# Prefix layer norm in single tiles, and wv split and used by halves, in an eight-core attention and feed-forward block

**Profiler page.** One profiled execution on the slowest core, in us unless ns is written; L12 is line 12 of the kernel. 1 busy time (PEld: TensorE's weight loads), 2 busy tenths in 40 slices (PEclk: granted clock), 3 DMA queues, 4 the chain that ended last, 5 costly groups with the idle time before them and its releaser, 6 DMA issues.

```text
span 76.2 us, 1410 instructions; the slowest of 8 cores (75.0 to 76.2 us)
## 1 busy us (share of the span) xinstructions
PE 70.0 (92%) x506; PEld 58.4 (77%) x506; DVE 51.5 (68%) x124; ACT 42.6 (56%) x100; POOL 26.6 (35%) x47
## 2 busy tenths in 40 slices
PE   4995999999998899999999999999999999989930
PEld 4994797869884788998989996889996686587700
DVE  0744586997799999899751988479997692230550
ACT  5020543868829799998930007998338468556000
POOL 5604358444049009950000001985023206900000
PEclk9999999999999999999999999999999999999999
DMA  0897989999830000000000000000000000000052
GB/s 1 192 136 143 206 329 376 307 232 216 182 114 0 0 4 0 0 4 9 0 0 0 0 0 0 0 9 0 0 0 0 0 0 4 9 0 0 0 184 91
DMA packets 3143, 5.24 MB, mean 69 GB/s; under 512 B 496, under 2 KB 1920, under 8 KB 3136
## 3 DMA queue, kind: packets, MB, share of 16 engines
q1 hardware_dynamic: 2960, 5.11, 26.0%
q10 hardware_dynamic: 176, 0.03, 0.4%
HBM read 4.62 MB, written 0.52 MB: 68 GB/s over the span
## 4 chain that ended last, share of the span: by engine, by line
PE 77%; DVE 5%; DMA 5%; POOL 5%; issue 2%; ACT 1%; SPq 0%; POOLq 0%
PE bank L708 6%; DMA x_pre<-x_pre_dram 5%; PE bank L868 5%; PE bank L710 5%; PE bank L709 5%; PE bank L908 5%; PE bank L955 4%; PE bank L826 4%; PE bank L775 4%; POOL wv_lo L267 4%; PE bank L968 3%; PE bank L945 3%; PE bank L721 3%; PE bank L878 3%; PE bank L730 3%; PE bank L844 3%
## 5 line engine op out<-in xcount | busy, mean ns | idle before, releaser
L968 PE MATMUL bank<-zeros 128*128 128x128 f32 x54 | 8.5, 321 | 1.1 <-POOL zeros L248 1.1
L968 PEld LDWEIGHTS bank<-zeros 128*128 128x128 f32 x54 | 8.0, 233 | 1.4 <-POOL zeros L248 1.1
L364 ACT ACTIVATE sq<-bank 128x128 f32<-128x128 f32 x16 | 4.2, 292 | 7.5 <-PE bank L878 7.4
L631 DVE SCALAR_TENSOR_TENSOR gate<-bank,rrms,gate 128x128 f32<-128x128 f32 x16 | 4.5, 344 | 1.9 <-POOL rrms L311 1.3
L309 POOL TENSOR_TENSOR meansq<-ssq,eps_sum 128x4 f32<-128x4 f32 x4 | 0.8, 200 | 14.2 <-ACT sq L364 14.2
L315 POOL TENSOR_TENSOR rstd<-var,neg_half 128x1 f32<-128x1 f32 x4 | 2.3, 571 | 8.6 <-DVE var L647 8.6
L609 DVE COPY_PREDICATED probs<-causal,bank 128x512 f32<-128x512 uint32 x4 | 2.7, 736 | 3.0 <-PE bank L868 2.5
L945 PE MATMUL bank<-lowT_own,v_hi 128*128 128x256 f32 x16 | 4.1, 294 | 0.3 <-DVE lowT_own L657 0.3
L908 PE MATMUL bank<-wo,wg 128*128 128x256 f32 x16 | 4.2, 386 | 0.0
L267 POOL TENSOR_TENSOR wv_lo<-wv,wv_hi 128x1024 fp32r<-128x1024 f32 x1 | 2.8, 2761 | 4.1 <-DVE after L515 4.1
L311 POOL TENSOR_TENSOR rrms<-meansq,neg_half 128x4 f32<-128x4 f32 x4 | 4.0, 1008 | 0.3
(11 more groups left out here) (182 smaller groups left out, 207.9 us busy)
## 6 DMA issues: line engine op xcount, KB each, us to landing
x_pre<-x_pre_dram SPq DMA_DIRECT2D x4, 128.0 KB, 4.4
x_own<-x_own_dram SPq DMA_DIRECT2D x2, 256.0 KB, 6.6
wv<-wv_dram SPq DMA_DIRECT2D x1, 512.0 KB, 8.2
wg<-wg_dram SPq DMA_DIRECT2D x1, 512.0 KB, 9.5
wo<-wo_dram SPq DMA_DIRECT2D x1, 512.0 KB, 12.2
v<-v_dram SPq DMA_DIRECT2D x1, 512.0 KB, 13.4
out<-x_pre SPq DMA_DIRECT2D x4, 128.0 KB, 2.0
wk<-wk_dram SPq DMA_DIRECT2D x1, 256.0 KB, 7.1
```

What stands on the lines that cost most here:

```text
L364: s = act.activation(sq[:, hh, e], banks[SCORE_BANK[pair][hh]][:, e], ACT.Square, accum_out=ssq[:, j, 2 * m + hh:2 * m + hh + 1])
L631: yj = dve.scalar_tensor_tensor(out=y[:, j, e], in0=banks[SCORE_BANK[pair][hh]][:, i * dv:(i + 1) * dv], scalar=rrms[:, j, 2 * m + hh:2 * ...
L968: mm(banks[WARM_BANK][:, 0:P], zeros[:, :], zeros[:, :], start=True, stop=True)
```

**Old kernel.**

| what | value |
|---|---|
| median time of 3 runs | 77.94 us (77.47 to 78.26) |
| the profiled execution's own time | 77.95 us |
| its span, slowest core (core 4) | 76.2 us |
| spans of the 8 cores | 75.0 to 76.2 us |
| TensorE (PE) busy | 70.0 us, 92% |
| VectorE (DVE) busy | 51.5 us, 68% |
| ScalarE (ACT) busy | 42.6 us, 56% |
| GpSimd (POOL) busy | 26.6 us, 35% |
| chain of waits that ended last | PE 77%, DVE 5%, DMA 5%, POOL 5% |

**Task.**

```python
def _L0_attn_ref(x, Wq, Wk, Wv, Wg, gk_w1, gk_w2, gk_b2, g_norm_w, Wo):   # x is layer-normed
    q, k, v = x @ Wq, x @ Wk, x @ Wv
    gk = jax.nn.log_sigmoid(x @ gk_w1 @ gk_w2 + gk_b2) / GATE_NORM
    ...
    Bcum = jnp.cumsum(gc, axis=3)
    def step(Hst, inp):                    # one chunk of 64 tokens, gated linear attention
        qg, kg = qi * jnp.exp(bi) * scale, ki * jnp.exp(-bi)
        o_inter = jnp.einsum('bhcd,bhde->bhce', qg, Hst)
        A = jnp.einsum('bhtd,bhsd->bhts', qg, kg) * causal
        o_intra = jnp.einsum('bhts,bhse->bhte', A, vi)
        ...
    o_n = o / rms * g_norm_w
    g = (x @ Wg).reshape(B, L, H, dv)
    o = o_n * g * jax.nn.sigmoid(g)
    return o.reshape(B, L, H * dv) @ Wo
...
x = x + _L0_attn_ref(_layernorm(x, axis=-1), ...)     # (4, 1024, 256), 4 heads
x = x + _L0_ffn_ref(_layernorm(x, axis=-1), ...)      # low-rank feed-forward
```

**Modification.** Prefix tiles 2 and 3 go singly through moments, power and transposition: each has its own power on GpSimd, and their transposes go to two banks, taken by ScalarE in two pieces of 128x256. The addition of epsilon moves from GpSimd to VectorE for all prefix and own tiles. The power of own tiles 0 and 1 comes before the w2 subtraction on GpSimd. wv is rounded and subtracted in two halves (128x512), the first rounding before the own low-rank product is taken, the first subtraction before the wait on the scan; each k of a wv product waits for its half. One of the three warm-up matmuls before the second low-rank product is gone.

```diff
--- before.py
+++ after.py
@@ -175,7 +175,9 @@
 
 
         WARM_BANK, W2_BANK = 7, 6
-        XT_BANKS = ((5, 6), (0, 1))
+        XT_PIECES = (((5, 0, 2), (6, 2, 2)), ((0, 0, 2), (1, 2, 1), (5, 3, 1)))
+        XT_BANKS = tuple(tuple(piece[0] for piece in pieces) for pieces in XT_PIECES)
+        HALF = T // 2
         LOW_BANK = (2, 2)
         Z_BANK = ((0, 1), (0, 1))
         KPRE_BANK, K_BANK, Q_BANK = (3, 4), (7, 5), (2, 6)
@@ -207,8 +209,12 @@
 
         def normed_T(g, i):
 
-            n = T // len(XT_BANKS[g])
-            return banks[XT_BANKS[g][i]][:, 0:KC * n].rearrange("p (k t) -> p k t", k=KC), slice(i * n, (i + 1) * n)
+            bank, first, n = XT_PIECES[g][i]
+            return banks[bank][:, 0:KC * n * P].rearrange("p (k t) -> p k t", k=KC), slice(first * P, (first + n) * P)
+
+        def pieces_of_half(g, h):
+
+            return sum(1 for piece in XT_PIECES[g] if piece[1] * P < (h + 1) * HALF)
 
         block = ctx.enter_context(nc.Block())
 
@@ -267,20 +273,25 @@
                 pool.tensor_tensor(flat(split[name][1][:, :, :]), flat(raw[name][:, :, :]),
                                    flat(split[name][0][:, :, :]).bitcast(F32), ALU.subtract).then_inc(lo_of[name], 1)
 
-            def norm_rstd(g, js):
-
-                pool.wait_ge(mv_done[g], js[-1] + 1)
+            def value_weight_lo(k):
+                pool.wait_ge(hi_of["wv"], k + 1)
+                pool.tensor_tensor(split["wv"][1][:, k, :], raw["wv"][:, k, :], split["wv"][0][:, k, :].bitcast(F32), ALU.subtract).then_inc(lo_of["wv"], 1)
+
+            def norm_rstd(g, js, n):
+
                 at = slice(js[0], js[-1] + 1)
-                pool.tensor_tensor(var[g][:, at], mv[g][:, at, 1], eps[:, 0:len(js)], ALU.add).then_inc(var_done[g], 1)
-                pool.wait_ge(var_done[g], js[-1] // 2 + 1)
+                pool.wait_ge(var_done[g], n)
                 pool.tensor_tensor(rstd[g][:, at], var[g][:, at], neg_half[:, at], ALU.pow).then_inc(rstd_done[g], 1)
 
             pool.wait_ge(consts, 2)
             pool.wait_ge(after_zero, 2)
             pool.wait_ge(probs_zero, 1)
-            norm_rstd(PRE, (0, 1))
-            norm_rstd(PRE, (2, 3))
-            pool.wait_ge(rstd_done[PRE], 2)
+            norm_rstd(PRE, (0, 1), 1)
+            norm_rstd(PRE, (2,), 2)
+            norm_rstd(PRE, (3,), 3)
+            norm_rstd(OWN, (0, 1), 1)
+            pool.wait_ge(rstd_done[PRE], 3)
+            pool.wait_ge(rstd_done[OWN], 1)
             pool.wait_ge(xn_done[PRE], NT)
             pool.wait_ge(w2_hi, 1)
             pool.wait_ge(w2_taken, 1)
@@ -288,12 +299,12 @@
                 rows = slice(group * LOW, (group + 1) * LOW)
                 pool.tensor_tensor(w2_split[rows, :], w2[rows, :], w2_split[rows, :].bitcast(F32), ALU.subtract).then_inc(w2_lo, 1)
             pool.wait_ge(w2_lo, GROUPS // 2)
-            norm_rstd(OWN, (0, 1))
-            norm_rstd(OWN, (2, 3))
+            norm_rstd(OWN, (2, 3), 2)
             pool.wait_ge(xn_rest, 2)
             weight_lo("wq")
+            value_weight_lo(0)
             pool.wait_ge(after_done, MC)
-            weight_lo("wv")
+            value_weight_lo(1)
             pool.wait_ge(cum_done, 2 * NT * MC)
             pool.wait_ge(xn_hi, 1)
             pool.tensor_tensor(flat(xn_split[1][:, :, :]), flat(xn[PRE][:, :, :]), flat(xn_split[0][:, :, :]).bitcast(F32),
@@ -391,6 +402,10 @@
                     act.wait_ge(h_ps, 4 * pair + b + 1)
                     act.activation(flat(hT[pair][:, 2 * b:2 * b + 2, :]), banks[H_BANK[b]][:, :], ACT.Gelu_apprx_tanh).then_inc(gelu_done, 1)
 
+            def value_weight_hi(k):
+                act.wait_ge(in_of["wv"], 16)
+                act.activation(split["wv"][0][:, k, :], raw["wv"][:, k, :], ACT.Copy).then_inc(hi_of["wv"], 1)
+
             def weight_hi(name):
                 act.wait_ge(in_of[name], 16)
                 act.activation(flat(split[name][0][:, :, :]), flat(raw[name][:, :, :]), ACT.Copy).then_inc(hi_of[name], 1)
@@ -403,7 +418,7 @@
             act.activation(w2_split[:, :], banks[W2_BANK][:, 0:DK], ACT.Copy).then_inc(w2_hi, 1)
             act.activation(w2[:, :], banks[W2_BANK][:, 0:DK], ACT.Copy).then_inc(w2_taken, 1)
             weight_hi("wk")
-            take_xT(PRE, (1,))
+            take_xT(PRE, (1, 2))
             norm((0, 1))
             take_low(PRE)
             act.activation(norm_scale[:, :], norm_w, ACT.Copy, scale=float(dv) ** 0.5).then_inc(norm_scaled, 1)
@@ -412,8 +427,9 @@
             take_xT(OWN, (1,))
             act.wait_ge(neg_done, 1)
             soft_gates(PRE)
+            value_weight_hi(0)
             take_low(OWN)
-            weight_hi("wv")
+            value_weight_hi(1)
             soft_gates(OWN)
             act.preload_act_table_set("exp_and_others")
             act.wait_ge(after_zero, 1)
@@ -483,6 +499,9 @@
                 for j in js:
                     dve.wait_ge(stats_done[g], j + 1)
                     dve.bn_aggr(mv[g][:, j, :], stats[g][:, j, :]).then_inc(mv_done[g], 1)
+                at = slice(js[0], js[-1] + 1)
+                dve.wait_ge(mv_done[g], js[-1] + 1)
+                dve.tensor_scalar(var[g][:, at], mv[g][:, at, 1], EPS, None, ALU.add).then_inc(var_done[g], 1)
 
             def norm_shift(js, n):
 
@@ -529,10 +548,12 @@
             dve.wait_ge(w1_hi, 1)
             dve.tensor_tensor(w1_split[:, :, 1::2, :], w1.to_broadcast([P, KC, GROUPS, R]), w1_split[:, :, 1::2, :].bitcast(F32), ALU.subtract).then_inc(w1_lo, 1)
             norm(PRE, (0, 1), 1, xn_done[PRE])
-            norm_moments(PRE, (2, 3))
-            norm(PRE, (2, 3), 2, xn_done[PRE])
+            norm_moments(PRE, (2,))
+            norm_moments(PRE, (3,))
+            norm(PRE, (2,), 2, xn_done[PRE])
+            norm(PRE, (3,), 3, xn_done[PRE])
             norm_moments(OWN, (0, 1))
-            rest_xT(PRE, (0, 1))
+            rest_xT(PRE, (0, 1, 2))
             norm_shift((0, 1), 1)
             norm_moments(OWN, (2, 3))
             dve.wait_ge(hi_of["wk"], 1)
@@ -710,22 +731,21 @@
                 return mm(dst, left[1], right[0], start=False, stop=last)
 
             def transpose_tokens(g, js):
-                n = NT // len(XT_BANKS[g])
                 for j in js:
                     if g == OWN and j >= 2:
                         pe.wait_ge(xn_rest, j - 1)
                     else:
                         pe.wait_ge(xn_done[g], j + 1)
+                    bank, first, n = next(piece for piece in XT_PIECES[g] if piece[1] <= j < piece[1] + piece[2])
                     for k in range(KC):
-                        at = (k * n + j % n) * P
-                        t = nc.tensor.transpose(banks[XT_BANKS[g][j // n]][:, at:at + P], xn[g][:, j, k * P:(k + 1) * P], ident[:, :])
-                    if j % n == n - 1:
+                        at = (k * n + j - first) * P
+                        t = nc.tensor.transpose(banks[bank][:, at:at + P], xn[g][:, j, k * P:(k + 1) * P], ident[:, :])
+                    if j == first + n - 1:
                         t.then_inc(xT_ps[g], 1)
 
             def gate_low_part(g, part, h):
 
-                n = T // len(XT_BANKS[g])
-                t = slice(h * n, (h + 1) * n)
+                t = slice(h * HALF, (h + 1) * HALF)
                 for k in range(KC):
                     s = mm(banks[LOW_BANK[g]][:, t], w1_split[:, k, :, :], xT_p[g][part][:, k, t],
                            start=(part == h == k == 0), stop=(part == 1 and k == KC - 1), skip_group_check=True)
@@ -733,12 +753,12 @@
 
             def gate_low_high(g, h):
                 pe.wait_ge(w1_lo, 1)
-                pe.wait_ge(xT_hi[g], h + 1)
+                pe.wait_ge(xT_hi[g], pieces_of_half(g, h))
                 gate_low_part(g, 0, h)
 
             def gate_low_rest(g):
                 pe.wait_ge(xT_lo[g], len(XT_BANKS[g]))
-                for h in range(len(XT_BANKS[g])):
+                for h in range(2):
                     s = gate_low_part(g, 1, h)
                 s.then_inc(low_ps[g], 1)
 
@@ -756,9 +776,8 @@
             def project_T_high_half(name, g, bank, h):
 
                 pe.wait_ge(hi_of[name], 1)
-                pe.wait_ge(xT_hi[g], h + 1)
-                n = T // len(XT_BANKS[g])
-                s = slice(h * n, (h + 1) * n)
+                pe.wait_ge(xT_hi[g], pieces_of_half(g, h))
+                s = slice(h * HALF, (h + 1) * HALF)
                 for m in range(MC):
                     if bank[m] in XT_BANKS[g]:
                         pe.wait_ge(xT_lo[g], XT_BANKS[g].index(bank[m]) + 1)
@@ -799,8 +818,12 @@
 
             def project(name, j, bank, done, ks=range(KC)):
 
-                split_ready(name)
+                if name == "wg":
+                    split_ready(name)
                 for k in ks:
+                    if name == "wv":
+                        pe.wait_ge(hi_of[name], k + 1)
+                        pe.wait_ge(lo_of[name], k + 1)
```

(2 more changed lines are left out.)

**Predicted.** TensorE and what feeds it were taken to set the end in turns; 0.35 us at the front plus 0.56 us for wv, 0.9 us off 77.94 us, gave 77.05 us, range 76.6 to 77.7 us.

**Effect.** New time over old: 0.9887, so faster.

The changed kernel takes 77.08 us (76.79 to 77.22, 4 runs), and the kernel before 77.90 us in 4 runs beside it. The ratio is 0.9887, 95% interval [0.9858, 0.9917]: faster by 1.1%, and 0.03 us from the 77.05 us that were forecast. The profiled execution took 76.79 us; its slowest core (core 2) spans 75.1 us, and its cores 74.0 to 75.1 us.

A forecast was written before the change was run, and what follows sets the result against it.

The forecast's parts named there:

- The wv step: At the first wv product: with wv rounded and subtracted by halves, TensorE's 0.56 us idle until 25.00 us goes.
- The front step: Ahead of and at the prefix transposes: epsilon on VectorE and tiles 2 and 3 taken singly save 0.35 us together.
- the addition of epsilon on VectorE: Ahead of the first transposes: moving it off GpSimd, where it took 0.19 us plus hand-overs, leaves about 0.2 us less.
- The other 0.15 us of the front: Second prefix bank: taken in 128x256 pieces instead of 0.60 us whole, the last is ready some 0.15 us sooner.
- The way to a slower time: ScalarE: first wv rounding precedes the late own low-rank take, gate chain slips, small pieces cost hand-overs: 78.3 us; slower by over 1%: 0.05.

**Why the time was right, and a step of it was not.**

**The main cause.** The gain comes from the first half of wv's subtraction, which GpSimd now does while it was idle ahead of VectorE's scan. With only the wv halves put into the kernel before, the kernel took 76.76 us against 77.73 us, ratio 0.9887 [0.9858, 0.9917], the same as the whole change (77.08 against 77.90 us). With all else of the change and wv whole, it was 77.89 against 77.73 us, ratio 1.0017: nothing gained. The end of the span was some 0.3 us longer in that kernel, by a cause that stays open, so the rest of the change could be worth up to 0.2 us, but not 0.9 us.

**The wv step was right in its mechanism and too small.** It was said that the 0.56 us for which TensorE waited for wv_lo goes, that the first half costs ScalarE at most 0.05 us and that the second ends before TensorE comes to it. So it was: the two halves were ready at 20.62 and 23.64 us, and the first product started at 24.18 us. The prediction put the end of the second half near 23.1 us, which its own numbers don't give: a start at 22.09 us and half of 2.76 us make 23.47 us. The error cost nothing, as 0.5 us of margin was left. But the wait cost more than its idle time. From the wq low product to the first wv product went 1.62 us before and 0.92 us after (mean of 8 cores), 0.70 us less, and the next matmul followed the first by 0.23 us instead of 0.31 us. Together that is 0.78 us where 0.56 us was put down, because the idle leaves out the overlap of two matmuls that is lost and the slow first matmul. All of it was still there at the last result additions, as forecast: on the cores where nothing came late, the stretch from the first transposes to the last result additions was 63.70 us before (2 cores) and 62.92 us with the halves alone (7 cores). In the whole change with both subtractions moved behind the scan, still as halves with a wait for each, most of it was lost (77.46 us against 77.73 us before, ratio 0.9975): the second k of the first product waited 0.48 us and its first matmul again took 0.47 us. In the whole change with the first product made to wait for both halves, nothing was lost (76.63 us against 77.73 us, ratio 0.9872), so it is the place of the first half that counts and not the finer wait.

**The front step was wrong in size, and this made the sum come out.** The prediction put 0.35 us on the front. Of this 0.2 us was for the addition of epsilon on VectorE. With that addition back on GpSimd the kernel lost nothing (76.73 against 77.68 us before, ratio 0.9876). It failed twice. The hand-over that goes was overrated: from the start of the aggregation to the power it is 0.68 us instead of 0.75 us on every core, so 0.07 us. And the prediction read it from core 4, which waited 0.91 us for its first normed tile because its prefix tokens landed late. The first transposes follow 0.56 us behind the start of that tile's normalization where the tile decides, and then by up to 1.07 us later than the warm-ups alone would allow. That was so on 5 of the 8 cores of the same trace, on three of them by 0.05 to 0.27 us only, and in the changed kernel's trace on 3 cores, by at most 0.15 us. On the others the warm-ups set the start, and a normed tile that comes 0.07 us sooner can't be seen.

**The other 0.15 us of the front is in the traces, and the times can't tell it from nothing.** Taking tiles 2 and 3 in two pieces made the stretch from their transposes to the product that waits for them 1.22 us instead of the usual 1.38 us, 0.16 us, as forecast. On the cores where nothing came late this is still there at the last result additions: 62.76 us from the first transposes in the changed kernel (2 cores), against 62.92 us with the halves alone. Yet in time the whole change was no faster than the wv halves alone (both 0.9887), and two variants of the whole change that differ from it only in an idle wait or in the engine of the epsilon came to 0.9872 and 0.9876. So on top of the halves the prefix part gives between nothing and 0.15%, which these intervals can't tell from nothing. On some cores the own tiles come late and may take the gain back: from the first to the second pair of own transposes went 1.37 us on the cores that had no delay and up to 1.80 us on others of the changed kernel's trace, and up to 1.91 us before. What holds those cores was not tried by itself, and neither were the single powers, the earlier own power or the removed warm-up.

**The sum.** 0.35 + 0.56 = 0.9 us was forecast. What the runs show is 0.8 to 0.9 us for wv (0.78 us in the traces, 1.1% in the times) and 0 to 0.15 us for the front. That 77.08 us came so near to the forecast 77.05 us is luck in part: the one error stood against the other.

**What was put on the other side did not come.** The way to a slower time was that the first rounding stands in front of the own low-rank take. In the changed kernel's trace the rounding ran from 18.60 to 19.24 us, 0.64 us and not half of 1.05 us, and the take started at 19.32 us, 0.04 us behind the matmul stretch it waits for (18.82 + 0.46 us by the chain). It was 0.03 to 0.05 us on all 8 cores, before and after, so the half fitted into the gap.

**What to carry to other kernels.**

When an in-order engine stands idle ahead of a wait, cut the work behind that wait and put the part that doesn't need the wait in front of it; what counted here was the place of the first half, and the finer waits of the consumer did nothing. Price a wait of TensorE by the time from the matmul before it to the second matmul behind it, since the first one behind a wait cost 0.24 us more of the chain here. Before a hand-over at the start is given a price, look at the same row on all cores: the slowest core may wait long for its data where others wait little or only for the warm-ups.

**What the runs showed of the hardware.**

The length of the same 17 warm-up matmuls (34 instructions in the trace, two for each) differs from core to core within one execution, and this sets when a core starts its real work if its first normed tile is there by then. These are the rows of cores 0 and 2 of the changed kernel, the shortest and the longest of 8:

```profile
1.06 5.43 PE L991 MATMUL bank<-zeros 128*128 128x128 f32 x34 [1.06 <-POOL zeros L254]
```

```profile
1.06 7.00 PE L991 MATMUL bank<-zeros 128*128 128x128 f32 x34 [1.06 <-POOL zeros L254]
```

From 1 to 3 us both cores ran 9 of these instructions; from 3 to 5 us core 0 ran 16 and core 2 ran 11. So both begin slowly and core 2 stays slow for longer, while the granted clock reads 1.00 in all these windows: here that record doesn't show what makes the difference. The Trainium skill, on the page "TensorE: Matmul & The Clock Gate", section "What's actually happening", says that the number of slow matmuls at a kernel's start varies from run to run. The trace agrees that it varies, here between the cores of one execution, with 5.43 to 7.00 us for the same work.

VectorE's cast of wg began behind the start of GpSimd's subtraction and ended 0.56 us behind it with wv whole (22.52 + 2.89 us against 22.09 + 2.76 us) and 0.55 us behind it with the second half (22.40 + 1.79 us against 21.98 + 1.66 us), where the cast of a tile of the same size that began ahead of the subtraction took 0.67 us. It looks blocked, not slowed. The 128x512 subtraction took 1.30 us with no cast beside it and 1.66 us beside the casts. The Trainium skill, page "SBUF — State Buffer", section "Who interferes with whom", says that a cast of VectorE can need the port pair that it shares with GpSimd and that the one that comes second waits for the whole instruction; the trace agrees, by the 0.56 and 0.55 us. In the before kernel this is the row of the cast:

```profile
22.52 2.89 DVE L477 CAST wg_hi<-wg 128x1024 fp32r<-128x1024 f32 x1
```

The cumulative scans behind the cast therefore started at 24.11 us instead of 25.33 us, on VectorE, which doesn't set the end in this stretch.

Two kernels with single prefix tiles and wv whole had a closing hand-over from TensorE's queue of 0.5 us on every core instead of 0.2 us, about 0.3 us at the end of the span. More waits in TensorE's stream did not change it. On their pages the instruction queue q14 moved 2 packets on every core, and 3 in all the other kernels; whether the two belong together was not tried, and the cause is open.
